# P times V with six heads of V per matmul, and one mask for both heads

## What was changed

Each P times V matmul streams the V of six heads from its own head on, 102 columns, where it streamed the 17 of its own head. The surplus columns land in the places of later heads, whose own matmuls overwrite them; V is padded by 85 columns at its end. The mask is kept once for both heads and read with a broadcast.

```diff
@@
-        mask = np.zeros((TC, NC, 2, TC + WINDOW - 1), f)
+        mask = np.zeros((TC, NC, TC + WINDOW - 1), f)
...
-        v1 = [sb(f"v1_{i}", [TC, NC, NH, VW]) for i in range(2)]
+        v1 = [sb(f"v1_{i}", [TC, NC * NH * VW + VPAD]) for i in range(2)]
         v2 = [sb(f"v2_{i}", [TC, NC, NH, VW]) for i in range(2)]
-        vprev = [sb(f"vp{i}", [WINDOW - 1, 2, NH, VW]) for i in range(2)]
+        vprev = [sb(f"vp{i}", [WINDOW - 1, 2 * NH * VW + VPAD]) for i in range(2)]
...
+        def heads_of(t, n):
+            return t[:, 0:n * NH * VW].rearrange("p (c h e) -> p c h e", c=n, h=NH)
+        def from_head(t, c, h):
+            return t[:, (c * NH + h) * VW:(c * NH + h + NG) * VW]
...
-            m = window[:, c, :].rearrange("p (e k) -> p e k", e=2)[:, :, 0:w]
+            m = window[:, c, 0:w].unsqueeze(1).to_broadcast([TC, 2, w])
...
-                out = Ob[0:TC, h * VW:(h + 1) * VW]
-                mm = pe.matmul(out, PT[u % 2][:, e * TC:(e + 1) * TC], v1[p][:, c, h, :], start=True, stop=c == 0,
+                out = Ob[0:TC, h * VW:(h + NG) * VW]
+                mm = pe.matmul(out, PT[u % 2][:, e * TC:(e + 1) * TC], from_head(v1[p], c, h), start=True, stop=c == 0,
                                skip_group_check=True)
                 if c:
-                    mm = pe.matmul(Ob[0:WB, h * VW:(h + 1) * VW], PT[u % 2][0:WB, 2 * TC + e * WB:2 * TC + (e + 1) * WB],
-                                   vprev[p][:, c - 1, h, :], start=False, stop=True, skip_group_check=True)
+                    mm = pe.matmul(Ob[0:WB, h * VW:(h + NG) * VW], PT[u % 2][0:WB, 2 * TC + e * WB:2 * TC + (e + 1) * WB],
+                                   from_head(vprev[p], c - 1, h), start=False, stop=True, skip_group_check=True)
```

More of the change, by code:

```diff
@@ L43 @@
 VW = HE + 1
+VPAD = (NH // 2 - 1) * VW
 EPS = 1e-5
@@ L95, in shape_constants @@
         q = (n * TC + i)[:, None]
-        mask[:, n, :, :len(j)] = np.where((j > q) | (j <= q - WINDOW), -1.0, 0.0)[:, None, :]
+        mask[:, n, :len(j)] = np.where((j > q) | (j <= q - WINDOW), -1.0, 0.0)
     c["c_window"] = mask.reshape(TC, -1)
@@ L166, in attention_stage @@
         ident = sb("ident", [128, 128])
-        window = sb("window", [TC, NC, 2 * (TC + WINDOW - 1)])
+        window = sb("window", [TC, NC, TC + WINDOW - 1])
         causal = sb("causal", [TC, TC])
@@ L550, in v_dve @@
                     c = j - 11
-                    for n, v in enumerate((v1[p], v2[p])):
+                    for n, v in enumerate((heads_of(v1[p], NC), v2[p])):
                         ins = dve.tensor_tensor(v[:, c, :, 0:HE],
@@ L555, in v_dve @@
                 else:
-                    ins = dve.tensor_tensor(vprev[p][:, j - 14, :, 0:HE],
+                    ins = dve.tensor_tensor(heads_of(vprev[p], 2)[:, j - 14, :, 0:HE],
                                             src[0:WINDOW - 1, 0:D].rearrange("p (h e) -> p h e", h=NH),
```

## What the kernel has to compute

```python
# q, k, v: [324, 16] per head, q already scaled by 16 ** -0.5
s = q @ k.T
s = where((j > i) | (j <= i - 64), -30000.0 + s, s)   # causal, window of 64
p = exp(s - s.max(-1))
o = (p @ v) / p.sum(-1)
```

## The kernel as it stood

| what | value |
|---|---|
| time, median of 3 runs | 3790.31 us (3784.65 to 3792.19) |
| span of the profiled execution | 3791.3 us |
| TensorE busy | 3128.1 us (83%) |
| VectorE busy | 1781.4 us (47%) |
| ScalarE busy | 1199.4 us (32%) |
| attention stage, 400 to 700 us: TensorE busy | 266.51 of 300 us |
| the same: VectorE, ScalarE busy | 171.15, 105.32 us |
| the same: granted TensorE clock | 0.65 |

### Profiler output for the unedited kernel

One profiled execution on the slowest core, in us unless ns is written; L12 is line 12 of the kernel. 1 busy time (PEld: TensorE's weight loads), 2 busy tenths in 40 slices (PEclk: granted clock), 3 DMA queues, 4 the chain that ended last, 5 costly groups with the idle time before them and its releaser, 6 DMA issues. The chain is left out here.

```text
span 3791.3 us, 59833 instructions
## 1 busy us (share of the span) xinstructions
PE 3128.1 (83%) x16041; PEld 2445.8 (65%) x16041; DVE 1781.4 (47%) x5018; ACT 1199.4 (32%) x3108; POOL 1045.8 (28%) x1134
## 2 busy tenths in 40 slices
PE   2899899898989899979824559996999855899977
PEld 1677777676767677858722338885666654677755
DVE  2566556565655566410382114444666471244433
ACT  1333333333333333322211116662112122344421
POOL 1111111110111111100006761126666116311246
PEclk9666666666666666679856669997999957999988
DMA  4554445354554544410012223332111031111113
GB/s 110 110 97 93 92 80 98 72 99 76 95 91 92 94 93 81 68 31 21 17 65 58 65 60 109 112 113 70 43 42 40 2 87 58 47 49 48 48 55 91
DMA packets 247731, 272.13 MB, mean 72 GB/s; under 512 B 63130, under 2 KB 229857, under 8 KB 244389
## 3 DMA queue, kind: packets, MB, share of 16 engines
q1 hardware_dynamic: 219878, 221.77, 27.7%
q0 software_dynamic: 27648, 47.90, 4.5%
HBM read 161.63 MB, written 107.84 MB: 71 GB/s over the span
## 5 line engine op out<-in xcount | busy, mean ns | idle before, releaser
L342 POOL TENSOR_TENSOR a_rstd<-a_bna,a_half 108x3 f32<-108x3 f32 x64 | 54.7, 855 | 1002.4 <-DVE a_bna L331 1002.4
L601 ACT ACTIVATE a_P<-a_P,a_nmax 108x171 f32<-108x171 f32 (+1 forms) x576 | 210.3, 412 | 226.0 <-DVE a_nmax L594 224.7
L592 DVE TENSOR_TENSOR a_P<-a_S,a_window 108x342 f32<-108x342 f32 (+1 forms) x288 | 134.4, 467 | 272.3 <-PE a_T L612 173.3
L636 PE MATMUL a_O<-a_v,a_PT 108*108 108x17 f32 x1152 | 253.6, 312 | 0.0
L636 PEld LDWEIGHTS a_O<-a_v,a_PT 108*108 108x108 f32 x1152 | 212.3, 246 | 28.2
L1997 POOL DMA_INDIRECT h_rows<-e_ys,h_pst x192 | 196.5, 1024 | 57.5 <-issue 55.8
L1559 POOL DMA_INDIRECT e_xs<-e0s_xst,e0s_pst x192 | 189.4, 987 | 64.3 <-issue 64.3
L443 PE MATMUL a_A<-a_xnT,a_w_qk 96*96 96x324 f32 x512 | 177.4, 497 | 2.3 <-ACT a_xnT L430 2.0
L609 PE MATMUL a_T<-a_ident,a_P 108*108 108x108 f32 x576 | 146.4, 351 | 38.5 <-ACT a_PT L622 37.0
L747 PE MATMUL a_O<-a_v,a_ST 108*108 108x17 f32 x1152 | 165.4, 285 | 0.0
L747 PEld LDWEIGHTS a_O<-a_v,a_ST 108*108 108x108 f32 x1152 | 162.1, 229 | 0.0
(11 more groups left out here) (385 smaller groups left out, 7402.7 us busy)
## 6 DMA issues: line engine op xcount, KB each, us to landing
a_stack<-a_parts_dram SPq DMA_DIRECT2D x384, 121.5 KB, 5.0
a_xin<-x SPq DMA_DIRECT2D x32, 1176.0 KB
a_parts_dram<-a_parts SPq DMA_DIRECT2D x64, 364.5 KB, 5.5
e_xs<-a_zeros SPq DMA_DIRECT2D x16, 1062.0 KB, 10.8
e0x_xb<-e_xs SPq DMA_DIRECT2D x177, 96.0 KB, 1.9
e_ys<-e0x_yo SPq DMA_DIRECT2D x177, 96.0 KB, 1.6
e_xs<-a_zeros SPq DMA_DIRECT2D x16, 528.0 KB, 11.7
e1x_xb<-e_xs SPq DMA_DIRECT2D x88, 96.0 KB, 1.9
```

Source lines behind the costliest of these rows:

```text
L592: dve.tensor_tensor(pm, s, m, ALU.add).then_inc(S_free[u % 2], 1)
L601: act.activation(pe_, pe_, ACT.Exp, bias=nmax[:, u % 3, e:e + 1]).then_inc(exp_ok, 1)
L636: mm = pe.matmul(out, PT[u % 2][:, e * TC:(e + 1) * TC], v1[p][:, c, h, :], start=True, stop=c == 0, skip_group_check=True)
```

## Measured

The edit cost 3.1% of the run time.

The changed kernel takes 3907.66 us (median of 4 runs, 3903.42 to 3929.6) against 3791.25 us for the kernel before (median of 4). The ratio is 1.0307, 95% interval 1.0282 to 1.0332: slower by 3.1%, about 116 us. The profiled execution has a span of 3906.5 us against 3791.3.

The account below looks back on a forecast made before the run. TensorE's own pace was taken to bound attention, with ScalarE bounding units at full clock. From 3790 us, a 204 us clock gain less 34 us for units before the rise gave 3620 us, range 3480 to 3890.

Parts of the forecast that it names:

- TensorE sets the pace, and softmax runs at half clock: Attention stage: TensorE busy nearly all the time sets a batch's length; softmax at 1.2 GHz, 2.81 us per two-head unit.
- At an unchanged clock the columns cost 100 to 150 us: P times V matmuls: 85 more columns each; weight loads hide over half, 100 to 150 us remain.
- the 296 us: All 1920 P times V instructions: 85 extra columns at 154 ns each where nothing hides them.
- its other side: Softmax: 70% filled is too little to raise the clock, columns only paid for, about 3890 us; slower had chance 0.33.
- The clock would rise for most of softmax: Softmax: wide V columns fill about 70% of a unit, joining neighbouring groups, so full clock for most of it.
- What I took as evidence for staying: After the rise near 933.8 us, the clock stayed high among mixed work counted near 70% filled.
- The row that spoke against it: Softmax before the change: the lone wide group at 897.61 us did not raise the clock.
- The gain had the clock risen: Softmax: 12 of 18 units a batch fall from 2.81 to about 1.75 us, bounded by ScalarE; 204 us over 16 batches.

## Review

### Why the prediction was wrong

The change made the kernel slower by 3.1% (ratio 1.0307, 1.0282 to 1.0332). **The main cause is the streamed columns of V themselves: TensorE is the limit in this stage, it ran most of the softmax at half clock (1.2 GHz) before and after, and each unit of two heads in chunks 1 and 2 went from 2.81 to 3.49 us.** (A batch has 18 units, six in each chunk of 108 tokens; the trace shows each V matmul as a pair of instructions.) Of the 115.2 us between the two spans, 112.8 lie in the attention stage. In most batches ten of the twelve such units run at half clock and pay 0.68 us; the two among the projections run at full clock and pay 0.34 us (a pair of V matmuls there went from 0.30 to 0.36 us, or from 0.21 to 0.32). That makes 16 x (10 x 0.68 + 2 x 0.34) = 120 us, against 113 measured. Chunk 0 cost nothing that shows, since TensorE waits for other engines there: from the scores of its fifth unit to those taken right before the first transposes of chunk 1 it took 9.48 us before and after, in the batch read.

That this is the cause was shown by runs. With the broadcast mask alone the kernel took 3801.37 us against 3802.12: the mask has no part in it. With three heads per matmul (51 columns) a unit took 3.04 us and the kernel 0.83% more than before: a width that has the same overlapping outputs and the padded V, too, pays only for its own columns.

Point by point:

- *TensorE sets the pace, and softmax runs at half clock.* Right for chunks 1 and 2 up to the projections: the granted clock was 0.50 with the engine busy all the time, 892 to 932 us before and 937 to 985 us after. Part of chunk 0 ran at 1.00, until the clock fell while TensorE waited.
- *At an unchanged clock the columns cost 100 to 150 us, because more than half of the 296 us hides behind weight loads.* The size is right: it was 113 us. The prediction had this as its other side, at 3890 us, and the measured 3908 us is that case. The reason is right in part. At 1.8 ns a column the eight V instructions of a unit add 8 x 154 = 1230 ns at half clock, and the unit paid 680: 45% was hidden there. The rest of the 296 us fell away in chunk 0, where the engine waits anyway, and in the units at full clock. That it is weight loads that hide columns, no run tests by itself.
- *The clock would rise for most of softmax, since the wide columns would fill about as much of a unit as the mixed work did that had kept it high.* **This is the step that failed.** It was two claims, that the clock would rise and that it would stay. It seldom rose: in most batches it stayed at 0.50 to the projections, as from 937 to 985 us, and a unit took 3.49 us there and not 1.75. And where it was high it didn't stay. In 4 of 16 batches it rose behind the lone group of twelve 192-column matmuls and fell again after 3 to 10 us; in the first batch it rose in chunk 0, at 111 us, which it did not with 17 or 51 columns, and fell at 118 us. With 306 columns in chunk 0 alone and 102 in the rest, the clock came into chunk 1 at 1.00, a unit took 2.09 us, and near 495 us it fell again, after four units, TensorE never idle in them. What I took as evidence for staying was a stretch of softmax mixed with 324- and 384-column projections; my count of columns put it level with a plain unit of the changed kernel, and it was no fair stand-in for one.
- *The row that spoke against it.* A group of twelve 192-column matmuls, 4 us long, left the clock at 0.50 in the batch before the change. I read it as a lone group that would be joined by its neighbours. After the change it stood among wider neighbours and again left it at 0.50 in most batches. But one batch is not all: the same group raised the clock for about 3 us in 2 of 16 batches before the change (1094 and 1292 us), and for 3 to 10 us in 4 of 16 after it. So the rise that was forecast came now and then, and what lacked was work behind it that held the clock.
- *The gain had the clock risen: 1.75 us a unit, bounded by ScalarE, so 1.06 us less in 12 units of a batch, 204 us in all.* Too large as well. At full clock the unit of 102 columns took 2.09 us with TensorE busy all the time and ScalarE about half of it, so the same sum gives 12 x 0.72 x 16 = 138 us. The mechanism exists, at a width that was not chosen. With 306 columns the mean clock in attention was 0.89 to 0.91, and the kernel took 3842.13 us, 1.1% more than the kernel before and not 3.1%, although it streams three times as much as with 102. With 204 columns the 8 of 16 batches that left chunk 0 at full clock kept it (2.75 us a unit in the one read), and of the 8 that had lost it there all but one went on at half clock (4.85 us). But at full clock a unit of 306 columns still takes 3.44 us against the 2.81 of 17 columns at half clock: the columns eat what they win.

The Trainium skill, "TensorE: Matmul & The Clock Gate", section "Why this matters for your kernels", advises keeping TensorE busy continuously to reach the full clock. By that rule the kernel before would have run its softmax at full clock, and there would have been nothing to win. The trace disagrees: the engine was recorded busy in every window from 892 to 932 us before the change and from 937 to 985 us after it, at 0.50. The same section warns against idle gaps to keep the clock high; here it also fell with no gap, near 495 us in the run with 306 columns in chunk 0 and 102 behind it, with the engine recorded busy in every window from 484 to 499 us.

What is left open: whether 306 columns would raise the clock from half in chunks 1 and 2, since with 306 it always came in high (in chunk 0 of the first batch they raised it, at 107 us); why the lone group raised it in some batches and not in others; and what property of the work (columns, rows used, weight loads between them) the chip goes by. No run here separates these.

### What to carry to other kernels

A busy TensorE is not yet one at full clock: look at the granted clock of the stretch, and at what stood before each rise and fall, before giving extra columns a price. Extra columns were paid where TensorE is the limit, so put them where it waits anyway: 306 columns in chunk 0 alone, where it waits for other engines, made the kernel 2.6% faster than before (3694.53 us against 3794.9), because the clock survived the waits and the units and wide matmuls behind them ran at full clock until it fell. Staying high and becoming high must be tested apart: with 204 columns 8 batches kept the full clock that they came in with, while 7 of 8 that came in at half didn't get it back from the same work. And read the clock in every batch before calling one batch typical.

### What the runs showed of the hardware that was not expected

- The clock depends on its own past: in one kernel, with the same 204-column work and TensorE busy throughout, chunks 1 and 2 of the softmax ran at 1.00 in one batch and at 0.50 in the next.
- Wider V matmuls can raise the clock as well as keep it: in chunk 0 of the first batch, which is entered at 0.50, it rose at 107, 109 and 111 us with 306, 204 and 102 columns, and with 51 and 17 it stayed at 0.50.
- In a pair of V matmuls (two instructions, one head) the columns of one seem hidden and those of the other not, up to some width. At half clock a pair of 108 keys took 0.47 us with 17 columns, 0.53 with 51, 0.62 with 102 and 0.95 with 204. The first 85 more columns cost 0.15 us. By the 192-column matmuls (1.8 ns a column) 85 columns are 154 ns in one instruction of the pair and 308 ns in both, so one of the two was paid. The next 102 cost 0.33 us, where both would be 0.37 us. A reading that fits is that the first instruction of a pair hides behind the weight load of the second; no run tests it by itself.
- In the batches read chunk 0 took no longer with 306 columns than with 17: from the scores of its fifth unit to those taken right before the first transposes of chunk 1, one batch took 9.0 us with 306 everywhere and 9.5 us before the change, part of that at half clock. With 17 and 102 columns the timeline shows waits of 0.4 to 1.3 us for ScalarE and VectorE there.
